# Layer 3's output stage inside its attention walk, one node block per sixteen tiles

## The edit

The output stage's separate block is gone. A new class `Outputs` holds its work for one node block in window order, and `attention_edges` calls its parts inside each engine's program, step s working on block s - 6 (VectorE's last three operations on block s - 7). All three products share one PSUM bank, and z, ht, xt, gates and diff have one buffer each, the loads and the result two. The blocks left after the walk follow in a loop; a window 49 in the order is written to window 48's rows first, and windows 48 and 49 are computed again at the end (52 blocks in all). In `gather_nodes` VectorE now adds x and h, and the sum is stashed in place of x; before, GpSimd added them in the output stage.

```diff
@@ class Nodes
     def keep_x(self, sp, k):
         v = self.window(mybir.EngineType.SP, k)
-        sp.wait_ge(self.rooted, k + 1)
-        sp.dma_start(self.g.stash_d[:, bass.ds(v * D, D)], self.x_of(v)).then_inc(self.x_kept, 16)
+        sp.wait_ge(self.joined, k + 1)
+        sp.dma_start(self.g.stash_d[:, bass.ds(v * D, D)], self.both[:, :]).then_inc(self.x_kept, 16)
...
+    def join(self, dve, k, first=False):
+        v = self.window(mybir.EngineType.DVE, k)
+        dve.wait_ge(self.normed, k + 1)
+        if not first:
+            dve.wait_ge(self.x_kept, 16 * k)
+        self.nc.vector.tensor_tensor(self.both[:, :], self.x_of(v), self.hc[:, :], ALU.add).then_inc(self.joined, 1)
...
+class Outputs:
...
+    def fetch(self, sp, k):
+        v = self.window(mybir.EngineType.SP, k)
+        if k >= 2:
+            sp.wait_ge(self.done, k - 1)
+        sp.dma_start(self.h[:, k % 2, :], self.g.stash_d[:, self.cols(v, NP)]).then_inc(self.landed[k % 2], 16)
+        sp.dma_start(self.both[:, k % 2, :], self.g.stash_d[:, self.cols(v)]).then_inc(self.landed[k % 2], 16)
+    def store(self, sp, k):
...
+            sp.wait_ge(self.done, k + 1)
+            sp.dma_start(self.out[bass.ds(v * P, P), :], self.res[:, k % 2, :]).then_inc(self.sent, 16)
...
+    def share(self, act, k):
...
+        for h in range(self.H):
+            at = h * (D // self.H)
+            act.nop(nofuse=True)
+            ins = nc.scalar.activation(self.z[:, at:at + D // self.H], self.acc[:, self.part(v, at, D // self.H)],
+                                       ACT.Copy, scale=self.den[:, h:h + 1])
+        ins.then_inc(self.evened, 1)
+    def move(self, act, k):
...
+        self.nc.scalar.copy(self.ht[:, :], self.po[:, 0:D]).then_inc(self.moved, 1)
+    def shift(self, act, k):
+        act.wait_ge(self.mixed, k + 1)
+        self.nc.scalar.activation(self.xt[:, :], self.po[:, 0:D], ACT.Identity, bias=self.bs[:, 0:1]).then_inc(self.biased, 1)
+    def squash(self, act, k):
+        act.wait_ge(self.gated, k + 1)
...
+        self.nc.scalar.activation(self.gates[:, :, :].rearrange("p k f -> p (k f)"), self.po[:, 0:2 * D],
+                                  ACT.Tanh).then_inc(self.acted, 1)
+    def turn(self, pe, k):
+        pe.wait_ge(self.landed[k % 2], 32 * (k // 2 + 1))
+        if k >= 1:
+            pe.wait_ge(self.acted, k)
+        self.nc.tensor.transpose(self.po[:, 0:D], self.h[:, k % 2, :], self.g.ident[:, :]).then_inc(self.turned, 1)
+    def mix(self, pe, k):
+        pe.wait_ge(self.moved, k + 1)
+        pe.wait_ge(self.evened, k + 1)
...
+    def gate(self, pe, k):
+        pe.wait_ge(self.biased, k + 1)
...
+    # cap, invert, take_apart, weigh, finish: VectorE, one operation each
...
@@ attention_edges, sync
+                    if late and s >= LAG + 2:
+                        o.store(sp, s - LAG - 2)
+                        o.fetch(sp, s - LAG)
@@ tensor, step s
                     if s < NS:
                         look_up(GS * s + 2)
+                    if late and s >= LAG:
+                        o.turn(pe, s - LAG)
...
                         look_up(GS * s + 5)
+                    if late and s >= LAG:
+                        o.mix(pe, s - LAG)
...
                             sum_up(S * b + k)
+                    if late and s >= LAG:
+                        o.gate(pe, s - LAG)
+                if late:
+                    for k in range(NS + 2 - LAG, o.EACH):
+                        o.turn(pe, k)
+                        o.mix(pe, k)
+                        o.gate(pe, k)
@@ scalar
+                    k = b + 1 - LAG
+                    if late and k >= 1:
+                        o.squash(act, k - 1)
                     if b + 2 < NS:
                         widen(b + 2)
+                    if late and k >= 0:
+                        o.share(act, k)
+                        o.move(act, k)
                     exps(b)
                     take_weights(b)
                     for j in range(GS):
                         put_beside(GS * b + j)
+                    if late and k >= 0:
+                        o.shift(act, k)
@@ vector, step s: cap ahead of product(GS * s), invert ahead of reduce(GS * s),
@@ take_apart ahead of make_selt(s + 1), weigh behind add(S * z + 11), finish behind add(S * z + 13)
+                if late:
+                    dve.wait_ge(added, T)
+                    for k in range(NS + 1 - LAG, o.EACH):
...
```

More of the change, by code:

```diff
@@ L675, in __init__ @@
         self.junk, self.hc, self.ht = st.sb("junk", [P, D]), st.sb("hc", [P, D]), st.sb("ht", [P, D])
-        self.vk = st.sb("vk", [P, 2 * D])
+        self.vk, self.both = st.sb("vk", [P, 2 * D]), st.sb("both", [P, D])
         self.pt, self.po = st.ps("pt"), st.ps("po")
         (self.ld, self.ready, self.squared, self.rooted, self.scaled, self.normed, self.turned, self.moved, self.projected,
-         self.biased, self.queried, self.stored, self.h_kept, self.x_kept, self.dv) = (
+         self.biased, self.queried, self.stored, self.h_kept, self.x_kept, self.joined, self.dv) = (
             sem(f"{name}_{k}") for k in ("ld", "ready", "squared", "rooted", "scaled", "normed", "turned", "moved",
-                                         "projected", "biased", "queried", "stored", "h_kept", "x_kept", "ndv"))
+                                         "projected", "biased", "queried", "stored", "h_kept", "x_kept", "joined", "ndv"))
         self.loads = 3 + sum(b is not None for b in biases)
@@ L757, in norm @@
             act.wait_ge(self.h_kept, 16 * k)
+            act.wait_ge(self.joined, k)
         act.nop(nofuse=True)
@@ L816, in _ @@
                 nodes.load(sp)
-                nodes.keep_x(sp, 0)
                 for k in range(NW):
                     nodes.keep_h(sp, k)
+                    nodes.keep_x(sp, k)
                     if k >= 1:
                         nodes.store(sp, k - 1)
-                    if k + 1 < NW:
-                        nodes.keep_x(sp, k + 1)
                 nodes.store(sp, NW - 1)
@@ L890, in _ @@
                         nodes.scales(dve, i - 4)
+                    if q == 2 and i >= 4:
+                        nodes.join(dve, i - 4, first=i == 4)
                     if q == 3 and i >= 4:
@@ L894, in _ @@
                     nodes.scales(dve, k)
-                    nodes.add_bias(dve, k, first=False)
+                    nodes.join(dve, k)
+                    nodes.add_bias(dve, k)
 def gather_first(nc, g, sem, a, queries, own):
@@ L1320, in _, with __init__, window, cols @@
                 nc.vector.tensor_scalar(g.rest[:, :], pc[:, 0:NS], g.tile_f[:, 0:1], None, ALU.not_equal)
-def attention_edges(nc, g, sem, name, heads, queries, first, acc, aw):
+class Outputs:
+    H = 2
+    AW = D + H
+    EACH = NW + 2
+    def __init__(self, nc, g, sem, st, a, out, acc):
+        self.nc, self.g, self.a, self.out, self.acc = nc, g, a, out, acc
+        self.wskip, self.wg, self.wf = st.sb("wskip", [P, D]), st.sb("wg", [P, D]), st.sb("wf", [P, 2, D])
+        self.bs, self.den = st.sb("bs", [P, 1]), st.sb("den", [P, self.H])
+        self.both, self.h = st.sb("o_both", [P, 2, D]), st.sb("o_h", [P, 2, D])
+        self.z, self.ht, self.xt = st.sb("o_z", [P, D]), st.sb("o_ht", [P, D]), st.sb("o_xt", [P, D])
+        self.gates, self.diff = st.sb("o_gates", [P, 2, D]), st.sb("o_diff", [P, 2, D])
+        self.res = st.sb("o_res", [P, 2, D])
+        self.po = st.ps("o_po")
+        (self.ld, self.halved, self.clamped, self.capped, self.shared, self.evened, self.turned, self.moved, self.mixed,
+         self.biased, self.gated, self.acted, self.apart, self.weighed, self.done, self.sent) = (
+            sem(f"l3o_{k}") for k in ("ld", "halved", "clamped", "capped", "shared", "evened", "turned", "moved", "mixed",
+                                      "biased", "gated", "acted", "apart", "weighed", "done", "sent"))
+        self.landed = [sem(f"l3o_landed{b}") for b in range(2)]
+    def window(self, engine, k):
+        return window_of(self.nc, self.g, engine, k) if k < NW else LASTW - 1 + k - NW
+    def cols(self, v, at=0):
+        return bass.ds(v * D + at, D) if not isinstance(v, int) else slice(v * D + at, v * D + at + D)
+    def load(self, sp):
+        a, sent = self.a, self.ld
+        sp.dma_start(self.wskip[:, :], a["L3_gnn_Wskip"]).then_inc(sent, 16)
+        sp.dma_start(self.wg[:, :], a["L3_gnn_Wgate"][0:P, :]).then_inc(sent, 16)
+        sp.dma_start(self.wf[:, 0, :], a["L3_gnn_Wgate"][P:2 * P, :]).then_inc(sent, 16)
+        sp.dma_start(self.wf[:, 1, :], a["L3_gnn_Wfuse"]).then_inc(sent, 16)
+        sp.dma_start(self.bs[:, :], a["L3_gnn_bskip"].rearrange("(p o) -> p o", o=1)).then_inc(sent, 16)
+    def fetch(self, sp, k):
[5 more added lines that the diff above has]
+    def store(self, sp, k):
+        if k == 0:
+            sp.wait_ge(self.clamped, 1)
+        if k < NW:
```

(210 more changed lines are left out.)

## What the kernel has to compute

```python
h = relu(layernorm(x))                     # the layer's nodes
q, k, v = h @ Wq + bq, h @ Wk + bk, h @ Wv + bv          # two heads of 64
alpha = sum(q[dst] * k[src]) / 8           # per edge and head
w = softmax of alpha over the edges of one dst
agg = segment_sum(v[src] * w, dst)
t = agg + h @ Wskip + bskip
gate = sigmoid(concat(h, t) @ Wgate)
out = x + gate * tanh(t @ Wfuse) + (1 - gate) * h
```

## The kernel as it stood

| | us |
|---|---|
| median of three runs | 6241.76 |
| the profiled execution | 6252.64 |
| its span in the profile | 6250.4 |
| TensorE busy | 4152.0 (66%) |
| VectorE busy | 4049.3 (65%) |
| ScalarE busy | 1169.6 (19%) |
| GpSimd busy | 4145.2 (66%) |

### Profiler output for the unedited kernel

The page is one execution under the profiler, slowest core; times in us unless marked ns, Lnnn a source line. Parts: engine busy times, 40 slices in busy tenths (PEclk is TensorE's granted clock), DMA queues, the critical chain, the costliest instruction groups (busy, mean ns, idle before and its releaser), DMA issues. The chain is left out here.

```text
span 6250.4 us, 88299 instructions
## 1 busy us (share of the span) xinstructions
PE 4152.0 (66%) x18760; PEld 3314.1 (53%) x18760; DVE 4049.3 (65%) x11795; ACT 1169.6 (19%) x3245; POOL 4145.2 (66%) x4199
## 2 busy tenths in 40 slices
PE   4688778756666666797777777444444456666666
PEld 4577667645555555444555555333333345555556
DVE  8455555557788877745666666444444467877776
ACT  5122222221111111351000000011111011111113
POOL 1577777757777774104777777577777667777772
PEclk9767777766777777898888888555555567777777
DMA  2444444434444444265455545322222444444444
GB/s 56 130 109 115 116 115 116 116 93 132 135 129 127 127 132 85 69 251 195 153 157 158 156 154 148 62 67 66 66 65 67 62 125 128 129 135 128 129 134 84
DMA packets 437164, 737.19 MB, mean 118 GB/s; under 512 B 100858, under 2 KB 293203, under 8 KB 430196
## 3 DMA queue, kind: packets, MB, share of 16 engines
q0 software_dynamic: 173296, 436.67, 26.5%
q1 hardware_dynamic: 254884, 289.30, 14.0%
q10 hardware_dynamic: 8592, 6.82, 0.4%
HBM read 613.61 MB, written 120.01 MB: 117 GB/s over the span
## 5 line engine op out<-in xcount | busy, mean ns | idle before, releaser
L1386 POOL DMA_INDIRECT xh<-pair_d,src_i x1658 | 1696.5, 1023 | 590.2 <-issue 488.9
L2136 POOL DMA_INDIRECT l2e_rows<-msg_d,msg_i x829 | 796.6, 961 | 595.9 <-POOLq L2368 343.7
L955 POOL DMA_INDIRECT l0e_rows<-node_d,src_i x832 | 790.6, 950 | 309.6 <-issue 224.8
L811 POOL DMA_INDIRECT l2f_rows<-msg_d,msg_i x829 | 784.0, 946 | 287.8 <-issue 240.8
L1110 PE MATMUL l0e_ps<-l0e_rows,l0e_sel 128*128 128x256 f32 x1664 | 756.7, 551 | 245.6 <-DVE early_acc L1175 184.9
L847 PE MATMUL l2f_ps<-l2f_rows,l2f_sel 128*128 128x128 f32 x1664 | 428.4, 424 | 577.7 <-DVE l2f_sel L866 362.1
L847 PEld LDWEIGHTS l2f_ps<-l2f_rows,l2f_sel 128*128 128x128 f32 x1664 | 373.4, 316 | 660.0 <-DVE l2f_sel L866 398.4
L2230 PE MATMUL l2e_ps<-l2e_rows,l2e_sel 128*128 128x256 f32 x1664 | 566.1, 477 | 218.6 <-DMA l2e_rows<-msg_d,msg_i 187.9
L1175 DVE TENSOR_TENSOR early_acc<-early_acc,l0e_ps 128x264 f32 x832 | 356.9, 429 | 438.3 <-PE l0e_ps L1111 226.5
L878 DVE TENSOR_TENSOR xh<-xh,l2f_ps 128x128 f32 x832 | 239.2, 288 | 544.1 <-PE l2f_ps L847 437.7
L2230 PEld LDWEIGHTS l2e_ps<-l2e_rows,l2e_sel 128*128 128x128 f32 x1664 | 365.3, 238 | 402.5 <-issue 238.6
(11 more groups left out here) (430 smaller groups left out, 7587.8 us busy)
## 6 DMA issues: line engine op xcount, KB each, us to landing
l0e_rows<-in_edge_attr_dram SPq DMA_DIRECT2D x832, 64.0 KB, 1.9
msg_d<-l2a_msg SPq DMA_DIRECT2D x50, 1024.0 KB
l1te_local<-local_d SPq DMA_DIRECT2D x52, 512.0 KB
l2e_local<-local_d SPq DMA_DIRECT2D x52, 512.0 KB
l3te_local<-local_d SPq DMA_DIRECT2D x52, 512.0 KB
xh<-pair_d,src_i POOLq DMA_INDIRECT x1658
msg_d<-l2e_msg SPq DMA_DIRECT2D x50, 512.0 KB, 3.4
l0e_rows<-node_d,src_i POOLq DMA_INDIRECT x832, 2.5
```

What stands on the lines that cost most here:

```text
L811: pool.indirect_dma_start(rows[:, t % R, :], None, table, bass.IndirectOffsetOnAxis(index[:, t:t + 1], 0)) \
L955: pool.indirect_dma_start(rows[:, t % R, 0:D], None, table, bass.IndirectOffsetOnAxis(g.src_i[:, t:t + 1], 0)).then_inc(gathered[t % R], 16)
L1386: pool.indirect_dma_start(rows[:, t % R, :], None, g.pair_d, bass.IndirectOffsetOnAxis(g.src_i[:, t:t + 1], 0)).then_inc(gathered[n % RG], 16)
L2136: pool.indirect_dma_start(rows[:, t % R, :], None, table, bass.IndirectOffsetOnAxis(index[:, t:t + 1], 0)).then_inc(gathered[t % R], 16)
```

## Expected

The prediction took GpSimd's gathers to pace the walk, with VectorE's consumer barely keeping up. It summed 6242 - 65 (end) + 26 (walk) + 2 (gather tail) = 6205 us, range 6165 to 6260 us.

## On the chip

Run time went up by 1.0%.

The kernel takes 6302.67 us (median of 6 runs, 6295.61 to 6309.3) against 6241.35 us before, measured beside it: a ratio of 1.0100, 95% interval 1.0086 to 1.0114. It is 1% slower. Some executions of either kernel come out 1.5% and more longer; the ratios here leave them out, the medians do not.

The account below looks back on a forecast made before the run.

Parts of the forecast that it names:

- 88 us leave the end, about 23 us stay: Output stage at the end: 88 us leave; five blocks at 4 us and 3 us for the last store stay; 65 us saved.
- GpSimd sets the pace and the consumer of its gathers, VectorE's chain, has 0.45 us of slack per step: Layer 3 attention walk: GpSimd's gathers pace it, about 21.2 us per step; the consumer has some 0.45 us slack per step.
- 1.0 us per step is not hidden, 26 us in all after the slack: Output work in the walk: 1.0 us per step shows, less 0.45 us slack, 0.55 us times 47 steps, 26 us.
- VectorE's idle time of 164 us: Walk: VectorE idles 164 us before the additions, nearly all waiting for TensorE's sums, counted as idle time it does have.
- ScalarE's change between tanh and exp as the way to the other side: Walk: function switches and blocked queues cost 2 us per step beyond slack, 94 us, about 6271 us; slower given 0.18.
- The join in the gather ahead hides, up to 2 us in its tail: Gather ahead: VectorE's extra join and the new store order hide behind the gathers, costing up to 2 us in its tail.

## Looking back

### Why the prediction was wrong

The main cause: the walk's steps are paced by one chain through VectorE, ScalarE and TensorE that had no slack, and the output work was put on that chain. The walk grew by 116.7 us (1089.7 to 1206.4 us between its first and last addition to `acc`) while only 59.8 us left the end. When parts of that work were moved to three other places in their engines' order, with all work kept, 93.9 us of the growth went away and the kernel came from 1.0100 to 0.9938 of the time before. The forecast sum had 26 us for the walk's growth, so this term alone is 91 us too small.

- *88 us leave the end, about 23 us stay.* Nearly right: 89.2 us stood behind the last addition before, 29.4 us after. The blocks left over take about 5.9 us each (their skip products start at 6280.13, 6286.03 and 6291.94 us), not 4 us. The next block's first operation on VectorE, the cap on its softmax denominators, and the scaling on ScalarE behind it start only when the block ahead is finished (cap at 6284.77 us, behind a last operation at 6284.56 us), and TensorE's granted clock is 0.52 in this stretch. How the excess divides between the two was not measured.
- *GpSimd sets the pace and the consumer of its gathers, VectorE's chain, has 0.45 us of slack per step.* This step failed. The slack was read from 23.3 us in which VectorE's products waited for gathers, spread over 52 steps. But 20.4 us of that lie ahead of 5300 us and 2.7 us behind 6100 us; between the two the products waited 0.2 us in all, so the consumer ran at its own pace and there was no slack to spend. GpSimd hardly waited either (0.6 us): from step 10 to step 45, counted from 0, a step took 21.29 us and sixteen gathers 21.24 us, and the gathers' lead (from the start of a step's fourth gather to the start of its first product) stayed between 10.3 and 12.6 us. These were two nearly equal paces. After the change the lead grew from 9.7 us in step 2 to 29.0 us in step 13, where the buffer of 48 tiles is full, and GpSimd waits 100.2 us for VectorE.
- *1.0 us per step is not hidden, 26 us in all after the slack.* This is the mis-sized term: measured about 2.5 us, 116.7 us over some 46 steps. VectorE's idle time of 164 us was taken as room for part of the new work, but 112 us of it lie in one place, ahead of the first addition of a step (2.5 us per step), and most of the rest in pieces of 0.2 us between additions, while the new operations stood elsewhere. The three elementwise operations (difference, weighting and result of an output block) stood on the way to `fall`, the drop in the running maximum that the exponentials wait for; moved into that wait they cost 42.6 us less. The cap stood right behind an addition that it waits for, 0.52 us in which VectorE did nothing; moved back behind two other operations it cost 31.9 us less. The mix, TensorE's skip and identity products, stood between its look-ups of queries and the first sum, exactly what VectorE waits for; moved behind the first four sums and the transpose of the scores it cost 42.1 us less. With all three moved the walk is still 22.8 us longer than before.
- *ScalarE's change between tanh and exp as the way to the other side.* It did not happen: ScalarE shows one table load in the whole walk, 1.28 us at 5045.2 us, as it did before the change (at 5053.2 us), and from 5300 to 6100 us the first exponential still stood waiting for VectorE's `fall` 4.7 us per step (159.5 us, 34 times; before 184.9 us, 38 times). The slower side was named, with 6271 us, but by the wrong mechanism.
- *The join in the gather ahead hides, up to 2 us in its tail.* No cost is seen: the walk's first gather started at 5013.5 us after and 5018.0 us before. But in the four runs with moved work, which have the same join, it started between 5008.6 and 5026.5 us, so 2 us could not be seen this way.

Busy time fits a walk bound by dependences: in each 200 us from 5300 to 6100 us VectorE was busy 147.0 to 150.7 us after and 155.5 to 159.3 us before, and GpSimd 139 to 141 against 154 us, while the step grew longer. The Trainium skill, Perfetto Trace Analysis, section Roofline, calls a kernel with low use of both matmul and memory latency-bound, by stalls and dependences. The walk agrees only in part: it moves 123 to 127 GB/s, where another stretch of the kernel before moved 251 GB/s, but TensorE is busy 118 to 122 us of 200 us, which is not little. It is the three moves that show the dependence.

### What to carry to other kernels

Idle time of an engine is room for new work only where it stands in that engine's order: find the wait in the timeline of one step and put the new operations into it, not into the half of the step that the next wait depends on. Where a deep buffer lies between producer and consumer, waits on neither side in the middle of a loop mean that their paces are nearly equal, not that there is slack; follow the lead of the one over the other through the loop. Work that depends on the engine's last operation goes a few operations later, and TensorE's side work goes behind the products that another engine is waiting for.

### What the runs showed of the hardware that was not expected

The mix, the output block's skip and identity products, ran at the lower of TensorE's two clock levels. Busy us by engine in a stretch, then granted clock, DMA share and GB/s, of the kernel after, the whole step and its part from `fall` to the first addition:

```profile
5703.31:5727.54 24.23, 14.56 (x85) 12.76 (x84) 17.75 (x54) 4.75 (x14) 17.07 (x17) 0.79 0.41 124
5714.20:5722.10 7.90, 6.48 (x29) 6.16 (x30) 3.42 (x9) 1.83 (x9) 4.32 (x5) 0.51 0.55 174
```

TensorE had stood idle 4.83 us for the exponentials just before, and in the part that the first addition waits for the granted clock is 0.51, that is the level of 1.2 of 2.4 GHz; it was 0.50 in the same part before. So side work put there costs more: the two pairs of mix matmuls take 0.63 and 0.64 us there, and 0.39 us each behind the transpose of the scores, where the granted clock was 1.00 (with all three parts moved).

The length of this part follows the granted clock. In the kernel before, 14 of 35 steps had 0.55 or more in it and it took 6.28 us, against 7.04 us in the 15 steps under 0.52; in the kernel after none of 35 steps reached 0.55. The mean over these steps was 0.540 before, 0.518 after, and 0.535 and 0.541 with the cap alone and with the elementwise operations alone moved. That fits most of the 0.25 and 0.39 us per step by which this part became shorter in those two runs, though no run tests it apart.

A dependence inside VectorE is not free. An addition that waits for the addition ahead of it starts 0.21 us after that one's end, and the cap started 0.52 us after it; the register load of the block number, which stands behind the same wait, takes 0.31 us, so the two would make up the 0.52 us, though they were not measured apart. Operations that do not wait for the one ahead start before its profiled end (a scan 0.60 us after the start of a 0.69 us product). The Trainium skill, VectorE: DVE Perf Modes, section The DRAIN you can't avoid, says that a semaphore after each of a chain of operations costs nothing extra. The trace agrees for the signal alone: product and scan both signal a semaphore, and there is no gap between them. It is waiting for the operation just ahead that costs, and moving the dependent cap alone took 31.9 us off the walk.
